# First mixture of experts: tokens moved to expert slots and back by indirect DMA instead of one-hot matmuls

## The edit

- Two DRAM buffers of 16 x 128 rows, `x_slots` and `out_slots`, are added. `x_slots` is filled with zeros at the program's start by two stores of 1 MB.
- The router's logits come first, ahead of the shared expert's first unit, and the selection runs behind that unit; the positions are counted after the first half of the shared expert.
- VectorE turns positions into row numbers. GpSimd scatters the eight tiles' rows to `x_slots`, first and second choice apart: 16 indirect DMAs of 128 rows of 1 KB, out-of-capacity rows dropped by the bounds check.
- The experts go in pairs. SyncE loads a pair's slots (256 KB), TensorE turns them, ScalarE copies them out; gate, up, down follow; each expert's result is stored to `out_slots`. Weights and slots are in rings of four pairs.
- When all 16 results have landed, GpSimd gathers them back in 16 indirect DMAs, and VectorE adds both rows times their weights to the shared expert's result.
- The one-hot matrices, `dispatch`, `turn_back` and `combine` are gone.

```diff
--- before.py
+++ after.py
...
+        st_cum, st_zero, dve_zero = sem("st_cum"), sem("st_zero"), sem("dve_zero")
+        x_slots, out_slots = (nc.dram_tensor(n, (E0 * CAP, D), F32, kind="Internal").ap() for n in ("x_slots", "out_slots"))
...
+                sp.wait_ge(dve_zero, 1)
+                for th in range(2):
+                    sp.dma_start(x_slots[th * NT * P:(th + 1) * NT * P, :].rearrange("(t p) d -> p t d", p=P),
+                                 y_acc[:, :, :]).then_inc(st_zero, 16)
...
+                nc.vector.memset(y_acc[:, :, :], 0.0).then_inc(dve_zero, 1)
...
+                    if i == 0:
+                        dve.wait_ge(st_zero, 32)
...
@@ -1040,23 +1050,38 @@
         with nc.Block() as block:
...
+                def load_pair(p):
+                    e2, r_ = slice(2 * p, 2 * p + 2), p % NW4
+                    sp.dma_start(wg[:, r_], A["L0_ffn_w_gate"][e2].rearrange("e (k p) i -> p e k i", p=P)).then_inc(ld_pair[r_], 16)
+                    sp.dma_start(wu[:, r_], A["L0_ffn_w_up"][e2].rearrange("e (k p) i -> p e k i", p=P)).then_inc(ld_pair[r_], 16)
+                    sp.dma_start(wd[:, r_], A["L0_ffn_w_down"][e2].rearrange("e (j p) n -> p e j n", p=IT)).then_inc(ld_pair[r_], 16)
+                def load_slots(p):
+                    sp.dma_start(xin[:, p % NW4], x_slots[2 * p * CAP:(2 * p + 2) * CAP, :]
+                                 .rearrange("(e c) d -> c e d", c=CAP)).then_inc(ld_pair[p % NW4], 16)
...
-                for eq in range(NQ):
-                    if eq == 2:
-                        sp.wait_ge(dve_res, NT)
-                        load_gate(sp, 1)
-                        sp.wait_ge(norm_h, 2 * NT)
-                        load_shift_scale(sp, 2)
-                    if eq >= 2:
-                        sp.wait_ge(pe_dn, 4 * (eq - 1))
-                    e4, r_ = slice(4 * eq, 4 * eq + 4), eq % 2
-                    sp.dma_start(wg[:, r_], A["L0_ffn_w_gate"][e4].rearrange("e (k p) i -> p e k i", p=P)).then_inc(ld_wu[r_], 16)
-                    sp.dma_start(wu[:, r_], A["L0_ffn_w_up"][e4].rearrange("e (k p) i -> p e k i", p=P)).then_inc(ld_wu[r_], 16)
-                    sp.dma_start(wd[:, r_], A["L0_ffn_w_down"][e4].rearrange("e (j p) n -> p e j n", p=IT)).then_inc(ld_wu[r_], 16)
+                for p in range(NW4):
+                    load_pair(p)
+                sp.wait_ge(dve_res, NT)
+                load_gate(sp, 1)
+                sp.wait_ge(norm_h, 2 * NT)
+                load_shift_scale(sp, 2)
+                sp.wait_ge(st_x, 16 * 2 * NT)
+                for p in range(NW4):
+                    load_slots(p)
+                for n in range(E0):
+                    sp.wait_ge(act_oe, n + 1)
+                    sp.dma_start(out_slots[n * CAP:(n + 1) * CAP, :], oe[:, n % 4, :]).then_inc(st_oe[n % 4], 16)
+                    if n % 2 and n // 2 + NW4 < NPAIR:
+                        load_pair(n // 2 + NW4)
+                        load_slots(n // 2 + NW4)
...
             @block.tensor
             def _(pe):
@@ -1067,11 +1092,8 @@
...
-                pe.wait_ge(pool_sh, 2)
...
-                for u in range(NIS):
-                    shared_up(u)
                 pe.wait_ge(dve_gw, 1)
-                pe.wait_ge(norm_hT, 2 * NT // 2)
                 for th in range(2):
+                    pe.wait_ge(norm_hT, NT // 2 + (NT // 4) * (th + 1))
                     tok = slice(th * 512, (th + 1) * 512)
                     for k in range(KD):
                         last = mm3(bank[4 + th][0:E0, :], (gate_t[:, 0, k, :], gate_t[:, 1, k, :]),
                                    (hT_hi[:, k, tok], hT_lo[:, k, tok]), k == 0, k == KD - 1)
                     last.then_inc(pe_lgt, 1)
-                shared_down(0)
-                shared_down(1)
+                pe.wait_ge(pool_sh, 2)
+                shared_up(0)
                 pe.wait_ge(act_lgt, 2)
                 for t in range(NT):
                     last = nc.tensor.transpose(bank[5][:, t * E0:(t + 1) * E0], lg_t[:, t * P:(t + 1) * P],
                                                ident[0:E0, 0:E0])
                 last.then_inc(pe_lg, 1)
-                shared_down(2)
-                shared_down(3)
-                shared_up(NIS)
-                shared_up(NIS + 1)
-                pe.wait_ge(dve_sel, 2)
+                for u in range(1, NIS):
+                    shared_up(u)
+                for u in range(4):
+                    shared_down(u)
+                pe.wait_ge(dve_sel, AT_SELECT)
                 sel = small[4]
...
-                for u in range(NIS + 2, 2 * NIS):
+                for u in range(NIS, 2 * NIS):
                     shared_up(u)
                 for u in range(4, 8):
                     shared_down(u)
-                def dispatch(eq):
...
+                def turn(p):
+                    pe.wait_ge(ld_pair[p % NW4], 64 * (p // NW4 + 1))
+                    if p >= 2:
+                        pe.wait_ge(act_xe, p - 1)
                     for k in range(KD):
...
+                        for e in range(2):
+                            last = nc.tensor.transpose(bank[p % 2][:, (2 * k + e) * P:(2 * k + e + 1) * P],
+                                                       xin[:, p % NW4, e, k * P:(k + 1) * P], ident)
+                    last.then_inc(pe_xe, 1)
...
-                def combine(u):
...
-                    turn_back(u)
+                turn(0)
+                turn(1)
                 up(0)
-                for eq in range(NQ):
-                    for n in range(4 * eq, 4 * eq + 4):
-                        if n % 4 < 3:
-                            up(n + 1)
-                        down(n)
-                    if eq + 1 < NQ:
-                        dispatch(eq + 1)
-                    for u in range(NT * eq, NT * (eq + 1)):
-                        combine(u)
-                        if eq + 1 < NQ:
-                            turn_back(u + NT)
-                    if eq + 1 < NQ:
-                        up(4 * eq + 4)
+                for n in range(E0):
+                    if n + 1 < E0:
+                        up(n + 1)
+                    down(n)
+                    if n % 2 == 0 and n // 2 + 2 < NPAIR:
+                        turn(n // 2 + 2)
...
             @block.scalar
...
-                for u in range(NIS):
-                    shared_silu(u)
                 for th in range(2):
                     act.wait_ge(pe_lgt, th + 1)
                     nc.scalar.copy(lg_t[:, th * 512:(th + 1) * 512], bank[4 + th][0:E0, :]).then_inc(act_lgt, 1)
+                shared_silu(0)
+                act.wait_ge(dve_rt, 2)
+                nc.scalar.activation(small[1], small[0], ACT.Exp).then_inc(act_ex, 1)
+                for u in range(1, NIS):
+                    shared_silu(u)
                 for u in range(4):
                     shared_y(u)
-                act.wait_ge(dve_rt, 2)
-                nc.scalar.activation(small[1], small[0], ACT.Exp).then_inc(act_ex, 1)
                 for u in range(NIS, 2 * NIS):
                     shared_silu(u)
-                nc.scalar.copy(h_r[:, 0], h[:, :, :]).then_inc(act_h, 1)
...
+                def slots_in(p):
+                    act.wait_ge(pe_xe, p + 1)
+                    if p >= 2:
+                        act.wait_ge(pe_up, 2 * p - 2)
+                    nc.scalar.copy(xe_t[:, p % 2].rearrange("p k c -> p (k c)"), bank[p % 2][:, :]).then_inc(act_xe, 1)
...
+                for n in range(E0):
+                    if n + 1 < E0:
+                        silu(n + 1)
+                    act.wait_ge(pe_dn, n + 1)
+                    if n >= 4:
+                        act.wait_ge(st_oe[n % 4], OE[n % 4] + 16 * (n // 4))
+                    nc.scalar.copy(oe[:, n % 4, :], bank[6 + n % 2][:, 0:D]).then_inc(act_oe, 1)
+                    if n % 2 == 0 and n // 2 + 2 < NPAIR:
+                        slots_in(n // 2 + 2)
             @block.gpsimd
             def _(pool):
@@ -1291,8 +1261,22 @@
                     pool.wait_ge(act_sh, i_ + 1)
                     nc.gpsimd.tensor_tensor(wr[:, 1], w, wr[:, 0].bitcast(F32), ALU.subtract).then_inc(pool_sh, 1)
                 norm_pool(pool, 1)
-                pool.wait_ge(act_h, 1)
-                nc.gpsimd.tensor_tensor(h_r[:, 1], h[:, :, :], h_r[:, 0].bitcast(F32), ALU.subtract).then_inc(pool_h, 1)
+                pool.wait_ge(norm_h, 2 * NT)
+                pool.wait_ge(dve_idx, 2)
+                for t in range(NT):
+                    for r in range(2):
+                        nc.gpsimd.indirect_dma_start(
+                            x_slots[:, :], bass.IndirectOffsetOnAxis(ap=to_slot[:, r, t:t + 1], axis=0), h[:, t, :], None,
+                            bounds_check=E0 * CAP - 1, oob_is_err=False).then_inc(st_x, 16)
+                pool.wait_ge(st_x, 16 * 2 * NT)
+                for i in range(4):
+                    pool.wait_ge(st_oe[i], OE[i] + 16 * E0 // 4)
```

(176 more changed lines are left out.)

36 lines of the change are left out of this document (2 added, 34 removed).

## The program it belongs to

```python
def moe(hidden_states, gate_w, w_gate, w_up, w_down, ws_gate, ws_up, ws_down):
    H, I, E, K, CAPACITY = 256, 176, 16, 2, 128
    x = hidden_states.reshape(-1, H)                       # 1024 tokens
    scores = softmax(einsum('th,eh->te', x, gate_w))
    topk_w, topk_idx = top_k(scores, K)
    flat_idx = topk_idx.reshape(-1)
    order = argsort(flat_idx)
    sorted_e, sorted_t = flat_idx[order], order // K
    counts = bincount(flat_idx, length=E)
    starts = cumsum(counts) - counts
    pos = arange(T * K) - starts[sorted_e]
    buf = zeros((E, CAPACITY, H)).at[sorted_e, pos].set(x[sorted_t], mode='drop')
    g = silu(einsum('ech,ehi->eci', buf, w_gate))
    u = einsum('ech,ehi->eci', buf, w_up)
    expert_out = einsum('eci,eih->ech', g * u, w_down)
    gathered = expert_out[sorted_e, pos]
    out_flat = zeros((T * K, H)).at[order].set(gathered)
    y = (out_flat.reshape(T, K, H) * topk_w[..., None]).sum(axis=1)
    sh = silu(x @ ws_gate) * (x @ ws_up) @ ws_down          # inner width 352
    return y + sh
# around it
x = x + gb * moe(h, ...)
```

## Where the time went without the edit

| | before |
|---|---|
| device time, median of 3 | 1326.37 us (1325.61 to 1334.72) |
| profiled execution: time, span | 1334.73 us, 1332.9 us |
| mean granted clock of TensorE, whole span | 0.922 |
| PE, PEld, DVE, ACT, POOL busy | 89%, 74%, 64%, 51%, 30% of the span |
| stretch 785 to 892 us (107 us): PE, DVE, ACT, POOL busy | 104.81, 61.60, 28.48, 0.00 us, clock 0.97 |
| DMA, whole span | 49.34 MB, 37 GB/s on average |

### Profiler output for the unedited kernel

One profiled execution on the slowest core, in us unless ns is written; L12 is line 12 of the kernel. 1 busy time (PEld: TensorE's weight loads), 2 busy tenths in 40 slices (PEclk: granted clock), 3 DMA queues, 4 the chain that ended last, 5 costly groups with the idle time before them and its releaser, 6 DMA issues. The chain is left out here.

```text
span 1332.9 us, 20614 instructions
## 1 busy us (share of the span) xinstructions
PE 1189.0 (89%) x7361; PEld 980.0 (74%) x7361; DVE 847.3 (64%) x2013; ACT 679.3 (51%) x1330; POOL 398.1 (30%) x355
## 2 busy tenths in 40 slices
PE   4479999999999999999984899997789998799997
PEld 1367888788787878888862678886677776588886
DVE  3877767776876777677746455553756666465555
ACT  3267777777778777777743322221554545422221
POOL 4314353354535335453445000002222323200001
PEclk9699999999999999999995979999777777799999
DMA  7021001010101101000009002201100000600000
GB/s 253 17 78 43 7 21 45 4 60 6 60 5 30 36 4 60 6 21 4 6 0 239 4 1 66 66 1 54 61 1 1 1 1 1 182 1 1 0 1 32
DMA packets 49108, 49.34 MB, mean 37 GB/s; under 512 B 4315, under 2 KB 41907, under 8 KB 49007
## 3 DMA queue, kind: packets, MB, share of 16 engines
q1 hardware_dynamic: 49007, 48.03, 12.0%
HBM read 45.87 MB, written 2.15 MB: 36 GB/s over the span
## 5 line engine op out<-in xcount | busy, mean ns | idle before, releaser
L192 PE MATMUL bank<-hT_hi,halves 128*128 128x256 f32 (+4 forms) x820 | 273.6, 334 | 13.1 <-DVEq L858 9.6
L853 DVE SCALAR_TENSOR_TENSOR arena<-bank,arena 128x255 f32<-128x255 f32 (+2 forms) x576 | 232.8, 475 | 72.7 <-ACT arena L719 72.7
L193 PE MATMUL bank<-hT_lo,halves 128*128 128x256 f32 (+4 forms) x820 | 253.4, 309 | 0.0
L194 PE MATMUL bank<-hT_hi,halves 128*128 128x256 f32 (+4 forms) x820 | 253.4, 309 | 0.0
L192 PEld LDWEIGHTS bank<-hT_hi,halves 128*128 128x128 f32 (+3 forms) x820 | 154.2, 188 | 35.8 <-issue 16.1
L193 PEld LDWEIGHTS bank<-hT_lo,halves 128*128 128x128 f32 (+3 forms) x820 | 154.7, 189 | 11.8 <-issue 1.5
L739 ACT ACTIVATE bank<-bank 128x512 f32<-128x512 f32 x192 | 108.5, 582 | 106.2 <-PE bank L615 105.6
L194 PEld LDWEIGHTS bank<-hT_hi,halves 128*128 128x128 f32 (+3 forms) x820 | 154.3, 188 | 11.0 <-issue 2.0
L867 DVE TENSOR_TENSOR arena<-bank,arena 128x512 f32<-128x512 f32 x192 | 126.5, 687 | 23.9 <-ACT bank L739 16.5
L644 PE MATMUL bank<-arena 128*128 128x256 f32 x512 | 123.0, 384 | 6.4 <-POOL arena L811 6.4
L719 ACT ACTIVATE arena<-bank,arena 128x256 f32<-128x256 f32 x192 | 98.3, 564 | 57.4 <-PE bank L194 55.3
(11 more groups left out here) (261 smaller groups left out, 2251.2 us busy)
## 6 DMA issues: line engine op xcount, KB each, us to landing
arena<-in_L_attn_Wx SPq DMA_DIRECT2D x8, 512.0 KB, 3.5
arena<-in_L_attn_Wz SPq DMA_DIRECT2D x8, 512.0 KB, 5.1
arena<-in_L_attn_Wout SPq DMA_DIRECT2D x8, 512.0 KB, 3.8
mod<-mod_rows SPq DMA_DIRECT2D x4, 1024.0 KB, 5.3
arena<-in_L_wmod SPq DMA_DIRECT2D x2, 1536.0 KB, 10.1
arena<-in_L_ffn_w_gate SPq DMA_DIRECT2D x4, 704.0 KB
arena<-in_L_ffn_w_up SPq DMA_DIRECT2D x4, 704.0 KB
arena<-in_L_ffn_w_down SPq DMA_DIRECT2D x4, 704.0 KB
```

What stands on the lines that cost most here:

```text
L192: nc.tensor.matmul(out, left[0], right[0], start=first, stop=False)
L193: nc.tensor.matmul(out, left[0], right[1], start=False, stop=False)
L194: return nc.tensor.matmul(out, left[1], right[0], start=False, stop=last)
L853: nc.vector.scalar_tensor_tensor(out=acc[:, p_, m % 2, sh:], in0=pair_of(i, p_)[:, (m % 2) * S:(m % 2 + 1) * S - sh], scalar=conv_w[:, ct, ...
```

## A guess before measuring

TensorE was taken to bound the kernel where the change acts, one-hot matmuls occupying most of 150 us. The mixture would end at 862 instead of 925 us: 1326.4 - 63 + 4 = 1267 us, range 1245 to 1302 us.

## Timing with the edit

Run time went down by 4.4%.

| | before | after |
|---|---|---|
| device time, median | 1326.49 us (1325.61 to 1334.72, 4 runs) | 1268.59 us (1267.89 to 1273.21, 4 runs) |
| ratio of times, 95% interval | | 0.9558 (0.9513 to 0.9602) |
| profiled execution: time, span | 1334.73, 1332.9 us | 1269.22, 1267.4 us |
| first DMA issue of the mixture's block | 699.35 us | 701.18 us |
| first DMA issue of the attention's block | 925.91 us | 860.43 us |

The change is 57.9 us faster by the medians and 65.5 us by the two profiled executions. The gap of 7.6 us between those numbers comes for the most part from TensorE's clock in the profiled execution of the kernel before, shown with the second experiment. The busy time of TensorE fell by 99.8 us between the same two executions, so about a third of what was taken off the engine, 34.3 us, came back as waiting.

A forecast was written before the change was run, and what follows sets the result against it.

The forecast's parts named there:

- slot numbers ready: Mixture's router: logits first, about ten microseconds sooner and without the exponential's wait, gives the slots' numbers at 758 us.
- issue of one indirect DMA: GpSimd's scatters and gathers: 1.3 us of issue each, estimated somewhat shorter than a plain transfer's landing; break-even near 3.2 us.
- landing of one: Indirect transfers through DRAM in the mixture: 2 us for one to land after its issue.
- shared expert ends: TensorE does the second shared half until about 777 us, while 16 scatters end at 781 us.
- experts start: After the scatters end at 781 us, loading slots ends at 784 us and the experts follow.
- experts end: Expert matmuls, turns and pipe fill take 50 us, to 834 us, before 2 us of cold clock.
- the cold clock: TensorE in the experts' stretch: 2 us added to the experts' end at 834 us.
- first gather: Sixteen gathers cannot start before the last expert's store, 3 us, is done: 839 us.
- last sum: End of the mixture: gathers add 21 us, the last row and sums 2 us: 862 us against 925 us.
- the zero stores: Stores of zeros at the program's start: claimed to hide under the scan.
- the give-back of 4 us: Start of attention: 4 us added back because TensorE enters it after a longer idle stretch.
- The 63 us: Mixture's saving: its end at 862 us against 925 us before, taken off 1326.4 us.

The follow-up runs named there:

- the second experiment: The kernel before with the dispatch matmuls of expert groups two to four left out, one-hot building kept: 1309.84 against 1329.39 us, ratio 0.9851.

## Review

### Why the prediction was right, and where its steps missed

The main cause of the 57.9 us (1326.49 to 1268.59 us) is that the one-hot matmuls left TensorE, which bounded the mixture. Two parts of them, taken out of the kernel before by themselves, show it: without three of four dispatches it took 19.6 us less, without 24 of 32 turns and combines 45.3 us less, while VectorE built every one-hot matrix in both. Taking one-hot building off VectorE instead (18 us of it between 785 and 890 us), with all matmuls kept, changed nothing (ratio 0.9992, 0.9969 to 1.0014). Between the two profiled executions TensorE is busy for 99.8 us less and the span is 65.5 us shorter; the other 34.3 us came back as waiting, nearly all of it in two holes of TensorE: 8.0 us for the scattered rows, and 34.1 us from the last expert to attention's first matmul, where it had waited 6.8 us before.

Step by step, in the mixture (us from the start of the span; the forecast's steps, and the changed kernel's trace):

| step | forecast | trace |
|---|---|---|
| slot numbers ready | 758 | 756.5 |
| issue of one indirect DMA | 1.3 | 1.28 scatter, 1.30 gather |
| landing of one | 2 | 2.4 scatter, 2.8 gather |
| shared expert ends | 777 | 774.1 |
| experts start | 784 | 782.1 |
| experts end | 836 with the cold clock | 832.4 |
| first gather | 839 | 835.4 |
| last sum | 862 | 860.2 |

- **The price of an indirect DMA held, though no row of the kernel before had it.** It was set a little under the landing time of a plain transfer of the same size (1.8 us at 128 KB). That the size came out right is luck: landing does not give the issue here, as SyncE issued a plain 128 KB store in 0.33 us (median of 16) that took 2.3 us to land. With eight gathers instead of sixteen the kernel took 1257.2 us, 11.4 us less, and the stretch from the first gather to the next block shrank by 10.7 us, against 8 times 1.30 us. For the gathers the price is issue: landings overlap, issues do not.
- **Scatters mostly hidden, gathers not at all.** It was forecast that TensorE has shared work until 7 us before the experts start. From the first scatter to the first expert's matmul were 24.6 us, of which TensorE waited 8.0 us. With eight scatters instead of sixteen the kernel took 1259.45 us, 9.1 us less, for 10.2 us of issue taken away: the wait of 8.0 us went, and the first matmuls behind it took 4.8 us instead of 6.9 us at the higher clock. The forecast had 2 us for this cold clock. With the router put back to its old place the kernel took 1278.96 us, 10.4 us more; the first scatter went out 7.4 us later and the mixture's block took 7.4 us longer. So most of what the early router is worth comes by way of the scatters.
- **Missed: the zero stores.** The prediction had the two 1 MB stores hide under the scan. In the four kernels that have them the mixture's block began at 701.2 to 702.7 us, in the four without at 698.5 to 699.9 us: about 2 us later. Some 1.2 us of that is their issue, which stands before the scan and not beside it: SyncE spends 1.1 us on it as the last work of the first block, and VectorE's first operation of the scan waited 3.74 to 3.76 us for that block to end in the four with the stores, 2.57 to 2.58 us in the four without. The rest of the 2 us had appeared by 100 us; what causes it is open.
- **Missed: the give-back of 4 us in attention.** It was given for TensorE's longer idle stretch ahead of it. From the start of attention's block to the end both profiles have 407.0 us. The short wait had already cost the same: in all eight profiled kernels the first 12 matmuls of attention took 2.82 us, after waits of 6.5 to 6.8 us in four of them and of 23.0 to 34.6 us in the others.
- **Missed: the profile it started from.** The 63 us were counted from a profiled execution of 1334.73 us, 8.2 us above the median, and then taken off the median. TensorE's clock had fallen to 0.50 there from 766 to 775 us; in another execution with the same matmuls and no fall, the mixture's block took 219.6 us instead of 226.6 us. Against the slower profile the mixture's block became 67.3 us shorter; against the one without the fall 60.3 us (219.6 to 159.3 us), and less the 2 us of its later start about 58 us, which is what the medians show (57.9 us). So 63 us less 4 us came this close by luck: a give-back that did not exist stood in for the clock in the profile.

### What to carry to other kernels

Where TensorE is busy for 98% of a stage (104.81 of 107 us before, from 785 to 892 us, a stretch that ends in the third group's combine), one-hot routing matmuls cost nearly their full length, and moving the rows by indirect DMA pays as long as the waits that can't be hidden are shorter: here about 35 us of added waits against about 100 us of matmuls. For transfers of 128 rows of 1 KB, as all were here, count the indirect DMAs by their number times the issue and not by their landing (other sizes were not run), and put whatever makes the indices ahead of other work that can cover the scatters. The gathers have nothing beside them here; the next gain would have to begin with them.

### What the runs showed of the hardware that was not expected

- TensorE's clock fell to half (granted 0.50, 9 us long) in some executions and not in others, in the same stretch of the same instructions; PE was busy for 8.67 of those 9 us. It costs 5 us in the shared down matmuls alone (12.18 against 7.17 us), and the wait of 1.4 us ahead of them was the same without the fall. Of 13 more executions of the kernel before, four with a mean clock of 0.921 to 0.925 took 1333.7 to 1335.2 us, nine with 0.927 to 0.931 took 1324.5 to 1330.4 us. One profile can be of either kind, so its clock is to be compared before it is set against a median.
- The granted clock was 0.56 over the 10 us that hold most of a wait of 8.0 us, and the first 40 matmuls behind it took 6.9 us; without the wait they took 4.8 us.
- A longer wait did not make what followed slower: the first 12 matmuls of attention took 2.82 us after 6.5 us of waiting as after 34.6 us.
